# DMA transposes in place of TensorE transposes in an attention and mixture-of-experts kernel on eight cores

### What does this kernel compute?

```python
x = L0_attn_x                                   # [16, 2048, 1024] float32
xn = layernorm(x)                               # over the last axis, eps 1e-5
# attention of xn with itself; lhs and rhs are scaled by one vector each
scores = einsum('nsd,ntd->nst', xn * w_lhs, xn * w_rhs)
attn = softmax(scores, axis=2)
a = einsum('nst,ntd->nsd', attn, xn)
# experts: 8, the best 2 per token, D = 1024, F = 2048
logits = einsum('BSD,DE->BSE', xn, router_kernel_DE)
w, idx = top_k(softmax(logits), 2);  w = softmax(w)
h = silu(einsum('BSD,EDF->BSEF', xn, gating)) * einsum('BSD,EDF->BSEF', xn, up)
y = sum over the 2 experts of w * einsum('BSEF,EFD->BSED', h, down)
out = x + a + y
```

### What does the change do?

All transposes but those of the first sequence's layer norm go from TensorE to DMA transposes that SyncE issues. For the probabilities one DMA per tile writes `attn_t`, which now has two buffers; `attn` stays single, so the exponentials of the next tile wait for the transpose of this one. For the gathered rows two DMAs per block write `xt`; `xg` and `xt` have three buffers, and the gathers run three blocks ahead. For the second sequence each normalized tile is transposed by a DMA; it is now normalized between the first 8 attention tiles, two tiles each. The down product of a block comes after the gate and up products of the next one, so `h_sb` has two buffers, and the last block's is done one half of the rows after the other. The first expert's weights are fetched one piece per attention tile, each after that tile's transpose. Routing, tables and first gathers come earlier (tile 25 for the tables, not 30), and VectorE takes the next row maximum ahead of side work.

```diff
+        xg = [place(f"xg{i}", 2 * D, BF16) for i in range(2)] + [xg2]
+        xt = [place(f"xt{i}", NDC * BLK, BF16) for i in range(2)] + [xt2]
         attn = place("attn", S, BF16)
-        attn_t = place("attn_t", S, BF16)
+        attn_t = [place(f"attn_t{i}", S, BF16) for i in range(2)]
...
-        Q_LOG = (3, 7, 11, 15)
-        Q_CUM = 19
-        Q_OH = 22
-        Q_IDX = 30
+        Q_LOG = (3, 5, 7, 9)
+        Q_RA = 10
+        Q_CUM = 13
+        Q_OH = 16
+        Q_IDX = 25
...
         def ln_pair(q):
-            return q < 2 * NP0 and q % 2 == 0
+            return q < NP0
...
             def ln_tile(n):
                 sp.wait_ge(a_xn, n + 1)
                 s, tc = n // LNT, n % LNT
+                if s == 1:
+                    p = tc // 2
+                    if p >= 2 and tc % 2 == 0:
+                        sp.wait_ge(d_fm[p % 2], 32 * (p // 2))
+                    sp.dma_start_transpose(out=fm3(1)[:, :, tc * 128:(tc + 1) * 128],
+                                           in_=xn_tm1[:, tc * D:(tc + 1) * D]).then_inc(d_fm[p % 2], 16)
...
+            def probs_t(q):
+
+                sp.wait_ge(a_exp, q + 1)
+                if q >= 2:
+                    sp.wait_ge(t_av, q - 1)
+                sp.dma_start_transpose(out=attn_t[q % 2][:].rearrange("p (kc t) -> p kc t", kc=LNT),
+                                       in_=attn[:]).then_inc(d_at[q % 2], 16)
...
             for q in range(NQ):
-                if ln_pair(q):
-                    ln_tile(LNT + q)
-                    ln_tile(LNT + q + 1)
+                probs_t(q)
                 if q >= 1:
                     sp.wait_ge(v_av, q)
...
+            def rows_t(j):
+
+                sp.wait_ge(d_xg[j % 3], 32 * (j // 3 + 1))
+                if j >= 3:
+                    sp.wait_ge(t_gu, (j - 2) * NFC)
+                xt3 = xt[j % 3][:].rearrange("p (dc t) -> p dc t", dc=NDC)
+                for i in range(2):
+                    sp.dma_start_transpose(out=xt3[:, :, i * 128:(i + 1) * 128],
+                                           in_=xg[j % 3][:, i * D:(i + 1) * D]).then_inc(d_xt[j % 3], 16)
...
             pool.wait_ge(t_av, LNT)
             for g in range(NGU):
+                pool.wait_ge(d_at[g % 2], 16 * ((LNT + g) // 2 + 1))
                 pool.dma_start(out=wgu[:, g * 4096:(g + 1) * 4096], in_=wgu_h[g * 128:(g + 1) * 128, :]).then_inc(d_gu0, 16)
...
             for j in range(NB):
-                if j + 2 < NB:
-                    pool.wait_ge(t_xt, 2 * (j + 1))
-                    gather(j + 2)
-                if j > 0:
-                    add_rows(j - 1, 0)
-                    if j + 1 == NB:
-                        add_rows(j - 1, 1)
+                if j >= 2:
+                    add_rows(j - 2, 0)
+                if j + 3 < NB:
+                    pool.wait_ge(d_xt[j % 3], 32 * (j // 3 + 1))
+                    gather(j + 3)
...
+                if j > 0:
                     for g in range(NGD):
-                        pool.wait_ge(t_d, j * NFC + 4 * g + 4)
-                        c = (j + 1) * NGD + g
+                        pool.wait_ge(t_d, (j - 1) * NFC + 4 * g + 4)
+                        c = j * NGD + g
...
             def exps(q):
                 s.wait_ge(v_mx, q + 1)
                 if q > 0:
-                    s.wait_ge(t_at, 2 * q)
+                    s.wait_ge(d_at[(q - 1) % 2], 16 * ((q - 1) // 2 + 1))
...
             for q in range(NQ):
-                t.wait_ge(a_exp, q + 1)
...
-                for half in range(2):
-                    for k in range(8):
-                        kc = half * 8 + k
-                        i = t.transpose(TB[half][:, k * 128:(k + 1) * 128], attn[:, kc * 128:(kc + 1) * 128], ident)
-                    i.then_inc(t_at, 1)
                 if q + 1 < NQ:
                     scores(q + 1)
...
+                t.wait_ge(d_at[q % 2], 16 * (q // 2 + 1))
                 for kc in range(16):
...
-                    if j + 1 < NB and fc == 7:
-                        rows_t(j + 1, 0)
-                if j + 1 < NB:
-                    rows_t(j + 1, 1)
...
+            gate_up(0)
+            for j in range(1, NB):
+                gate_up(j)
+                down(j - 1)
+            down_last(NB - 1)
```

More of the change, by code:

```diff
@@ L86, in build_nc @@
         xn_fm1 = place("xn_fm1", NDC * S, BF16)
-        h_sb = place("h_sb", NFC * BLK, BF16, b0)
-        y_sb = [place(f"y_sb{i}", 2 * D, F32, b0 + 8192 + 8192 * i) for i in range(2)]
-        sg_sb = [place(f"sg_sb{i}", BLK, F32, b0 + 24576 + 1024 * i) for i in range(3)]
+        h_sb = [place(f"h_sb{i}", NFC * BLK, BF16, b0 + 8192 * i) for i in range(2)]
+        y_sb = [place(f"y_sb{i}", 2 * D, F32, b0 + 16384 + 8192 * i) for i in range(2)]
+        sg_sb = [place(f"sg_sb{i}", BLK, F32, b0 + 32768 + 1024 * i) for i in range(3)]
+        xg2 = place("xg2", 2 * D, BF16, b0 + 36864)
+        xt2 = place("xt2", NDC * BLK, BF16, b0 + 40960)
         x0_sb = [place(f"x0_sb{i}", 2 * D, F32, b0 + 8192 * i) for i in range(NP0)]
@@ L162, in build_nc @@
         d_xr = [sem(f"d_xr{i}") for i in range(2)]
+        d_at = [sem(f"d_at{i}") for i in range(2)]
+        d_fm = [sem(f"d_fm{i}") for i in range(2)]
         d_out = [sem(f"d_out{i}") for i in range(2)]
@@ L167, in build_nc @@
         d_wd = [sem(f"d_wd_{g}") for g in range(NGD)]
-        d_xg = [sem(f"d_xg{i}") for i in range(2)]
+        d_xg = [sem(f"d_xg{i}") for i in range(3)]
+        d_xt = [sem(f"d_xt{i}") for i in range(3)]
         d_y = sem("d_y")
@@ L228, in fm_ready @@
                 return (v_fm, n // 2 + 1) if n % 2 == 0 else (a_fm, n // 2 + 1)
-            return a_fm, NP0 + n - LNT + 1
+            p = (n - LNT) // 2
+            return d_fm[p % 2], 32 * (p // 2 + 1)
         def ln_pair(q):
-            return q < 2 * NP0 and q % 2 == 0
+            return q < NP0
         def fm3(s):
@@ L290, in sync_prog @@
                         load_res(q + 1)
+                    if ln_pair(q - 1):
+                        ln_tile(LNT + 2 * (q - 1))
+                        ln_tile(LNT + 2 * (q - 1) + 1)
+            def rows_t(j):
[6 more added lines that the diff above has]
+                                           in_=xg[j % 3][:, i * D:(i + 1) * D]).then_inc(d_xt[j % 3], 16)
+            rows_t(0)
+            rows_t(1)
             sp.wait_ge(v_av, NQ)
@@ L294, in sync_prog @@
                 sp.wait_ge(d_out[i], 16 * (NQ // 2))
+            for j in range(2, NB):
+                rows_t(j)
             sp.wait_ge(d_y, 32 * NB)
@@ L335, in gpsimd_prog @@
             for g in range(NGD):
+                q = Q_IDX + 2 + g
+                pool.wait_ge(d_at[q % 2], 16 * (q // 2 + 1))
                 pool.dma_start(out=wd[:, g * 4096:(g + 1) * 4096], in_=wd_h[g * 128:(g + 1) * 128, :]).then_inc(d_wd0, 16)
+            pool.wait_ge(t_av, NQ)
+            gather(2)
             for j in range(NB):
-                if j + 2 < NB:
-                    pool.wait_ge(t_xt, 2 * (j + 1))
-                    gather(j + 2)
-                if j > 0:
-                    add_rows(j - 1, 0)
-                    if j + 1 == NB:
-                        add_rows(j - 1, 1)
+                if j >= 2:
[3 more added lines that the diff above has]
+                    gather(j + 3)
                 if j + 1 < NB:
@@ L352, in gpsimd_prog @@
                             bounds_check=last_gu, oob_is_err=False).then_inc(d_gu[g], 16)
-                        if j > 0 and g == 4:
-                            add_rows(j - 1, 1)
+                        if j >= 2 and g == 4:
+                            add_rows(j - 2, 1)
+                else:
+                    add_rows(j - 2, 1)
+                if j > 0:
                     for g in range(NGD):
-                        pool.wait_ge(t_d, j * NFC + 4 * g + 4)
-                        c = (j + 1) * NGD + g
+                        pool.wait_ge(t_d, (j - 1) * NFC + 4 * g + 4)
+                        c = j * NGD + g
                         pool.indirect_dma_start(
@@ L361, in gpsimd_prog @@
                             bounds_check=last_d, oob_is_err=False).then_inc(d_wd[g], 16)
-            for i in range(2):
-                add_rows(NB - 1, i)
+            for j in (NB - 2, NB - 1):
+                for i in range(2):
+                    add_rows(j, i)
         def vector_prog(v):
@@ L456, in add_attn @@
                 i.then_inc(v_av, 1)
-            def copy_attn_t(q):
-                for half in range(2):
[L460 to L463, removed]
             m1, cm, m2, dd, w1, w2, se = (small[:, 32 * i:32 * (i + 1)] for i in range(7))
@@ L676, in vector_prog @@
                     add_attn(q - 1)
-                copy_attn_t(q)
+                if q + 1 < NQ:
+                    row_max(q + 1)
                 if ln_pair(q):
-                    ln_stats(LNT + q)
-                if q == 16:
+                    ln_stats(LNT + 2 * q)
+                if q == Q_RA:
                     route_a()
```

(108 more changed lines are left out.)

23 lines of the change are left out of this document (6 added, 17 removed).

### What did one profiled run look like?

The page is one execution under the profiler, slowest core; times in us unless marked ns, Lnnn a source line. Parts: engine busy times, 40 slices in busy tenths (PEclk is TensorE's granted clock), DMA queues, the critical chain, the costliest instruction groups (busy, mean ns, idle before and its releaser), DMA issues.

```text
span 2377.5 us, 41979 instructions; the slowest of 8 cores (2327.6 to 2377.5 us)
## 1 busy us (share of the span) xinstructions
PE 2241.5 (94%) x16242; PEld 1527.8 (64%) x16242; DVE 620.7 (26%) x1440; ACT 554.5 (23%) x1366; POOL 665.6 (28%) x629
## 2 busy tenths in 40 slices
PE   4999999999999999999999999999999999999997
PEld 2444444444677777677677667667776767766775
DVE  5443434576312112111111111111111211111211
ACT  6434342323111121121121121111111111112111
POOL 0000000000244343343343343333333334333331
PEclk9999789999999999999999999999999999999999
DMA  8223228321624932682187229519519613952212
GB/s 271 88 81 125 80 72 166 101 72 54 134 32 83 195 55 39 133 151 32 32 173 116 33 47 168 107 36 193 92 32 178 111 28 59 169 94 40 34 26 36
DMA packets 104079, 223.95 MB, mean 94 GB/s; under 512 B 59984, under 2 KB 60240, under 8 KB 91600
## 3 DMA queue, kind: packets, MB, share of 16 engines
q0 software_dynamic: 85008, 162.25, 39.6%
q1 hardware_dynamic: 18880, 59.03, 7.5%
HBM read 1035.80 MB, written 66.06 MB: 463 GB/s over the span
## 4 chain that ended last, share of the span: by engine, by line
PE 82%; DMA 6%; DVE 4%; issue 4%; ACT 2%; another core or an unknown queue 1%; POOL 0%; DVEq 0%; SPq 0%; POOLq 0%; ACTq 0%
PE PS L966 43%; PE PS L986 21%; PE PS L944 9%; PE PS L849 5%; DMA out<-y_sb,sidx 2%; DMA wgu_sb<-wgu,igu 2%; DMA out<-xr 2%; PE PS L868 1%; DVE orr L638 1%; PE PS L910 1%; DVE lstat L405 1%; PE PS L833 1%; PE PS L932 1%; DVE attn_t L463 0%
## 5 line engine op out<-in xcount | busy, mean ns | idle before, releaser
L966 PE MATMUL PS<-xt,wgu_sb 128*128 128x256 bf16 x9984 | 1126.8, 274 | 51.2 <-issue 39.3
L966 PEld LDWEIGHTS PS<-xt,wgu_sb 128*128 128x128 bf16 x9984 | 976.3, 98 | 195.1 <-issue 72.3
L715 DVE TENSOR_TENSOR h_sb<-sg_sb,PS 128x256 bf16<-128x256 f32 x624 | 258.8, 420 | 1424.5 <-ACT sg_sb L818 889.6
L986 PE MATMUL PS<-wd_sb,h_sb 128*128 128x512 bf16 x2496 | 545.6, 379 | 3.8 <-DMA wd_sb<-wd,idn 3.8
L349 POOL DMA_INDIRECT wgu_sb<-wgu,igu x304 | 304.2, 1001 | 615.9 <-PE PS L966 534.9
L818 ACT ACTIVATE sg_sb<-PS 128x256 f32<-128x256 f32 x624 | 235.8, 385 | 870.2 <-PE PS L966 731.3
L986 PEld LDWEIGHTS PS<-wd_sb,h_sb 128*128 128x128 bf16 x2496 | 242.5, 98 | 289.7 <-issue 5.2
L358 POOL DMA_INDIRECT wd_sb<-wd,idn x152 | 150.2, 988 | 395.9 <-PE PS L986 395.9
L944 PE MATMUL PS<-xn_tm,attn_t 128*128 128x512 bf16 x1024 | 244.8, 401 | 1.4 <-DVE attn_t L463 1.4
L849 PE MATMUL PS<-xn_fm,xw 128*128 128x512 bf16 x1024 | 244.9, 401 | 1.2 <-ACT xn_fm L745 1.2
L824 ACT ACTIVATE y_sb<-PS,wrow 128x512 f32<-128x512 f32 x156 | 94.5, 689 | 545.2 <-PE PS L986 471.2
(11 more groups left out here) (126 smaller groups left out, 546.0 us busy)
## 6 DMA issues: line engine op xcount, KB each, us to landing
xr<-x SPq DMA_DIRECT2D x32, 512.0 KB, 3.6
out<-xr SPq DMA_DIRECT2D x32, 512.0 KB, 5.5
x_sb<-x SPq DMA_DIRECT2D x8, 1024.0 KB, 17.2
x_sb<-x SPq DMA_DIRECT2D x16, 512.0 KB, 5.8
xnd<-xn_tm SPq DMA_DIRECT2D x32, 256.0 KB, 5.4
wgu_sb<-wgu POOLq DMA_DIRECT2D x8, 1024.0 KB, 36.1
wgu_sb<-wgu,igu POOLq DMA_INDIRECT x304
wd_sb<-wd POOLq DMA_DIRECT2D x4, 1024.0 KB, 22.8
```

The costliest lines, as they stand in the source:

```text
L715: v.tensor_tensor(h_sb[:, fc * BLK:(fc + 1) * BLK], sg_sb[k % 3][:], GB[k % 3][:, BLK:2 * BLK], op=ALU.mult).then_inc(v_h, 1)
L966: i = t.matmul(GB[k % 3][:, which * BLK:(which + 1) * BLK], wgu[:, o + dc * 128:o + (dc + 1) * 128], xt[j % 2][:, dc * BLK:(dc + 1) * BLK] ...
L986: i = t.matmul(DB[2 * i2 + half][:], h_sb[:, fc * BLK + i2 * 128:fc * BLK + (i2 + 1) * 128], wd[:, fc * D + half * 512:fc * D + (half + 1) ...
```

### What were the times without the change?

| what | value |
|---|---|
| median of 3 runs | 2396.72 us |
| lowest of 3 runs | 2387.22 us |
| profiled execution, its own time | 2379.07 us |
| span of its slowest core | 2377.5 us |
| TensorE matmul busy | 2241.5 us (94%) |
| VectorE busy | 620.7 us (26%) |
| ScalarE busy | 554.5 us (23%) |
| GpSimd busy | 665.6 us (28%) |
| TensorE's share of the chain that ended last | 82% |
| TensorE busy, 0 to 150 us / 150 to 700 us | 106.9 / 525.1 us |
| TensorE busy, 1260 to 2370 us | 1062.6 us of 1110 |
| granted TensorE clock, 150 to 700 us / 1260 to 2370 us | 0.94 / 0.99 |
| busy share of the DMA engines, 1205 to 1260 us / 1260 to 2370 us | 1.02 / 0.49 |

### Did it help?

The kernel now needs 7.5% less time.

| what | before | after |
|---|---|---|
| median of ten runs | 2397.72 us | 2259.16 us |
| range | 2375.44 to 2703.22 us | 2196.48 to 2523.38 us |
| profiled execution, its own time | 2379.07 us | 2244.18 us |
| span of its slowest core (core 5 in both) | 2377.5 us | 2242.6 us |
| ratio, 95% interval | | 0.9249, 0.918 to 0.9318 |

By the ratio the change is worth 0.0751 x 2397.72 = 180 us.

A forecast was written before the change was run, and what follows sets the result against it. TensorE, busy 94% of the span, was taken to bound the kernel; 47.6 + 36.9 + 8.8 + 12 + 12.5 = 118 us leave it, 20 come back: 2397 - 118 + 20 = 2299, predicted 2300 us, between 2262 and 2395.

The forecast's parts named there:

- That the DMA transposes come in time: Attention stage: a 512 KB transpose lands in 5.5 us within 9.8 us, nothing exposed; block rows have some 40 us slack.
- The rival's 16.5 us: Attention tiles: transposes at three times 5.5 us make each of 32 tiles wait 6.7 us, 2513 us; slower had chance 0.12.
- The cost put back for contention and clock, 15 to 25 us: DMA contention with weight bursts, and denser TensorE work at a clock of 0.94 in attention, cost back 15 to 25 us.
- The terms for the transposes, 47.6 and 36.9 us: TensorE's queue: row transposes, 47.6 us, and transposes of the probabilities, 36.9 us, leave it and so leave the end.
- Half of the layer-norm waits: Second-sequence layer norm: of 18.0 and 7.0 us of TensorE waits on its tiles, half counted as gain, 12.5 us.
- the 51 us of idle before gate and up matmuls is mostly issue ... I count none: Expert stage: the late down product may take a few of these 51 us of TensorE idle; counted as zero.
- The 0.94 of the attention stage: TensorE's clock in the attention stage before the change; denser work there was counted within the 15 to 25 us cost.

### Why was the prediction wrong?

It said 2300 us, 2262 to 2395, and faster by over 2% with a chance of 0.76. The direction was right; the gain was 180 us (ratio 0.9249) where 97 were forecast, and the measured median of 2259.16 us lies below the range. The runs behind this part are single changes made to either kernel, and a second comparison of the two unchanged kernels on another chip (ratio 0.9172).

**The main cause of the gain.** TensorE bounds the kernel, and work and waits left its queue with almost nothing coming back. On a core that nothing else held up (core 6 in the second comparison) that was worth 2304.4 - 2171.7 = 132.7 us. Putting single parts back shows the pieces: with the row transposes back on TensorE such cores took 31 to 37 us more, with the probability transposes back 32 to 35 us more. Most of the rest is the layer norm of the second sequence, whose transposes were busy for 12 us and whose waits went from about 52 to 30 us, and small waits for weights and one-hot matrices; these were read from the traces and not put back. The slowest core, which sets the time, gained more, because the down product now comes one block late: that change alone took about 41 us off the time of the kernel before (interval 17 to 65 us).

**That the DMA transposes come in time: right, with some luck in the price.** The forecast was 5.5 us against 9.8 us of slack for those of the probabilities, and nothing exposed. They landed in 5.3 us (4.2 to 8.7), and TensorE waited 3 to 9 us for them in all. The 5.5 us came from a plain transfer on one core, though. In the trace of the kernel after, plain transfers of the same 512 KB took 2.8 and 4.1 us beside the 5.3 us of the transposes: a transposing DMA took 1.3 to 1.9 times as long as a plain one. The rival's 16.5 us, three times the 5.5 us, did not occur.

**The cost put back for contention and clock, 15 to 25 us: wrong.** The time shows none of it, although contention was there: beside weight loads the row transposes took 38 to 43 us instead of 3.5 us. They are issued some 97 us before their block begins, where the prediction gave them 40 us, and the idle before gate and up matmuls was 0.4 to 1.6 us on cores 4 to 7 of the second comparison. The denser attention stage ran at a granted clock of 1.00.

**The terms for the transposes, 47.6 and 36.9 us: too large.** They are sums of the busy times of groups, and a group overlaps the next by some 0.16 us in the trace. From start to start eight row transposes take 0.45 us and sixteen of the probabilities 0.89 us, so the terms are 78 x 0.45 = 35 us and 32 x 0.89 = 28.5 us, 21 us less together.

**Half of the layer-norm waits: too small.** 12.5 of 25 us were counted; on core 3 of the second comparison the idle before these transposes fell by 22.3 us (52.4 to 30.1). The short pauses had also lowered the clock behind them now and then: on core 5 the 32 matmuls behind one such pause took 8.76 us instead of 7.07.

**The step that failed most: "the 51 us of idle before gate and up matmuls is mostly issue ... I count none".** With this the late down product was put at nothing. The expert stage had been read on core 5 alone, where the waits for down weights were 3.8 us. On cores 0 to 3 of the same trace they were 28.5, 29.9, 46.4 and 38.2 us, and the time is that of whichever core is slowest. With the down product one block late, the last one split by rows and nothing else changed, the wait for down weights was 3.2 to 3.3 us on each of these cores, and the kernel took 2324.68 us against 2368.56 us, ratio 0.9826 (0.9723 to 0.9929), about 41 us. The idle of 51 us itself was not TensorE's own: it goes with stretches in which ScalarE stood still and did not empty TensorE's three banks (91.6 us in 27 waits on core 5). On core 5 of the first comparison it fell only from 51.2 to 36.9 us. On core 3 of the second, the slowest core before, the idle before gate, up and down matmuls fell from 56.5 + 16.8 to 10.9 + 3.3 us, 59 us, and the gate and up matmuls themselves took 1100.3 instead of 1136.0 us.

**The sum again.** As an estimate from these numbers: 97 us forecast, 20 for contention that did not come, 21 less for the transposes, 10 more for the layer norm and 41 for the late down product make 147 us. The remaining 33 us of the 180 are not shown by a run; the 25 us that the attention matmuls of core 5 took longer at the clock of the first trace (489.7 against 464.5 us) and the ScalarE stalls are the candidates.

**The clock.** The 0.94 of the attention stage was counted as something that denser work could make worse. In the first trace all cores ran at 0.81 for 140 to 300 us of it, in a second trace of the same kernel on another chip none did, and the kernel after had 1.00 on both. A theory formed from the two first traces was that short pauses bring this stretch about. They are not enough for it: the second trace has the same pauses without the stretch, and seven pauses of 4.3 us put into the kernel after cost 30.1 us of idle and about 11 us by a lower clock just behind each, without such a stretch. On the first chip it was not tried.

**Left open.** What holds ScalarE for 2 to 7 us at a time with its input ready was not found. On core 3 of the second comparison it was 115.7 us in 34 waits before and 15.3 us in 5 after, on core 5 of the first 91.6 us in 27 before and 108.6 us in 28 after, so it is not shown that the change lessens it; the late down product alone did not remove it (24.4 us of it reached TensorE on core 5 there). So the part of the gain on the slowest core that comes from this is measured but not explained. The gate and routing schedule, the pacing of the first weights and the split last product were not tried one by one.

### What carries over to other kernels?

In this kernel TensorE was busy 94% of the time, and moving its transposes to DMA paid in full: those of the probabilities had 9.6 us for a landing of 5.3 us, those of the rows 97 us for landings of up to 42.8 us. Look at the slowest landings beside other traffic, not at the median alone, before such a lead is cut; fewer row buffers were not tried. Take the price of a small group of instructions from start to start, not from its busy time. Where the slowest of several cores sets the time, read the waits of every core before a term is put at zero: a large gain can lie in a wait that the profiled core doesn't have.

### What did the runs show of the hardware that was not expected?

- A granted clock of 0.81 for 140 to 300 us on all eight cores in one execution of a kernel, and none of it in another execution of the same kernel on another chip (attention matmuls of core 5: 489.7 and 464.5 us).
- TensorE idle for 4.3 us, then 32 matmuls in 8.7 instead of 7.1 us, with 0.69 granted in the 5 us window that holds the end of the pause; full clock again within 10 us.
- A 512 KB DMA transpose landed in 5.3 us where plain transfers of 512 KB in the same trace took 2.8 and 4.1 us.
- A 256 KB DMA transpose landed in 3.5 us as a rule and in 38.0 to 42.8 us beside weight loads on the GpSimd queue; there the issue of the second of a pair lasted 32.1 to 34.7 us on SyncE, against 1.3 us as a rule.
- ScalarE stood still for up to 6.8 us at a time with no releaser on its core in the expert stage, in each trace on cores of one die only: cores 4 to 7 in the first six traces, cores 0 to 3 in the three of the last chip.
